# Causal masks by 64-row tiles, an earlier place for projection weights, and moved dequantisation steps

**Profile.** The page is one execution under the profiler, slowest core; times in us unless marked ns, Lnnn a source line. Parts: engine busy times, 40 slices in busy tenths (PEclk is TensorE's granted clock), DMA queues, the critical chain, the costliest instruction groups (busy, mean ns, idle before and its releaser), DMA issues.

```text
span 154.7 us, 2670 instructions; the slowest of 8 cores (153.5 to 154.7 us)
## 1 busy us (share of the span) xinstructions
PE 141.3 (91%) x1032; PEld 102.0 (66%) x1032; DVE 125.6 (81%) x172; ACT 118.0 (76%) x133; POOL 21.3 (14%) x40
## 2 busy tenths in 40 slices
PE   7999999999989899788699999999999999999950
PEld 7978777744556656332597876687668766887630
DVE  5436999865899999977798999999659599977682
ACT  3049891869999866899779999989999978792110
POOL 7400000303185073501100000000000000000000
PEclk9999999999999999999999999999999999999998
DMA  4899999999999998019854626650605430000011
GB/s 126 186 291 307 353 256 317 352 298 381 313 308 297 319 346 291 31 30 346 238 159 125 259 33 238 208 186 17 202 2 181 139 89 0 4 0 0 0 68 68
DMA packets 8795, 28.48 MB, mean 184 GB/s; under 512 B 1104, under 2 KB 1872, under 8 KB 8528
## 3 DMA queue, kind: packets, MB, share of 16 engines
q1 hardware_dynamic: 8784, 28.32, 58.3%
HBM read 27.79 MB, written 0.52 MB: 183 GB/s over the span
## 4 chain that ended last, share of the span: by engine, by line
PE 65%; DVE 20%; DMA 4%; issue 3%; POOL 2%; SPq 1%; ACT 1%; POOLq 0%; DVEq 0%
PE ps_s L720 30%; PE ps_o L728 13%; DVE red L437 8%; PE ps_s L642 7%; DMA wqk<-w_qk 4%; PE ps_o L688 4%; PE ps_x L621 2%; PE ps_o L629 2%; PE ps_x L699 2%; DVE stats L480 2%; PE ps_s L655 2%; POOL pt L374 2%; DVE w_a L162 1%; PE ps_x L613 1%; DVE y L507 1%
## 5 line engine op out<-in xcount | busy, mean ns | idle before, releaser
L136 ACT ACTIVATE side<-side 128x1536 f32<-128x1536 f32 (+3 forms) x63 | 64.7, 1046 | 0.2
L720 PE MATMUL ps_s<-xt,w_a 128*128 128x256 f32 (+1 forms) x144 | 25.6, 333 | 0.3 <-ACT xt L402 0.3
L720 PEld LDWEIGHTS ps_s<-xt,w_a 128*128 128x128 f32 x144 | 22.5, 191 | 4.8 <-issue 2.7
L374 POOL TENSOR_SCALAR_AFFINE_SELECT pt<-pt 128x512 f32<-128x512 f32 x16 | 12.5, 807 | 45.4 <-ACT pt L397 45.4
L397 ACT ACTIVATE pt<-ps_s 128x1536 f32<-128x1536 f32 x8 | 11.6, 1450 | 8.9 <-PE ps_s L642 8.9
L136 ACT ACTIVATE side<-w_a 128x768 f32<-128x768 int32 (+2 forms) x12 | 11.3, 942 | 8.2 <-DMA w_a<-q_codes 8.2
L151 DVE TENSOR_SCALAR side<-side 128x1536 f32<-128x1536 f32 (+3 forms) x21 | 15.3, 727 | 1.4 <-ACT side L136 1.3
L437 DVE TENSOR_REDUCE red<-ps_s 128x12 f32<-128x1536 f32 x8 | 14.0, 1755 | 2.2 <-PE ps_s L655 2.2
L720 PE MATMUL ps_s<-xt,w_c 128*128 128x256 f32 x64 | 14.5, 379 | 0.0
L720 PEld LDWEIGHTS ps_s<-xt,w_c 128*128 128x128 f32 x64 | 12.2, 190 | 3.4 <-issue 1.9
L158 DVE SCALAR_TENSOR_TENSOR w_a<-w_a,side 128x768 f32<-128x768 f32 (+2 forms) x12 | 13.2, 1102 | 0.2
(11 more groups left out here) (95 smaller groups left out, 222.5 us busy)
## 6 DMA issues: line engine op xcount, KB each, us to landing
scales<-absmax SPq DMA_DIRECT2D x9, 768.0 KB, 4.6
w_c<-q_codes SPq DMA_DIRECT2D x4, 768.0 KB, 13.5
w_a<-q_codes SPq DMA_DIRECT2D x7, 384.0 KB, 14.6
scales<-absmax SPq DMA_DIRECT2D x7, 384.0 KB, 15.4
w_a<-q_codes SPq DMA_DIRECT2D x3, 768.0 KB, 23.0
wqk<-w_qk SPq DMA_DIRECT2D x7, 256.0 KB, 8.1
w_d<-q_codes SPq DMA_DIRECT2D x2, 768.0 KB, 6.7
wv<-w_t SPq DMA_DIRECT2D x1, 1024.0 KB, 11.6
```

The source lines that it names most:

```text
L136: self.nc.scalar.activation(to, of, ACT.Prelu, bias=bias, scale=scale, alpha=slope).then_inc(self.bent[chain, n], 1)
L374: nc.gpsimd.affine_select(out=cut, in_=cut, compare_op=ALU.is_ge, fill=0.0, base=0, pattern=[[0, GROUP], [1, P]], channel_multiplier=-1).t ...
L720: done = nc.tensor.matmul(gate_up_bank(j)[:, matrix, cols], slots(j)[:, start:start + P], xt[:, k, cols], start=k == 0, stop=k == KT - 1)
```

**Timings so far.**

| what | value |
|---|---|
| median of 3 runs | 158.21 us (156.78 to 160.31) |
| profiled execution: its own time | 156.64 us |
| profiled execution: span of the slowest core | 154.7 us (cores 153.5 to 154.7) |
| granted TensorE clock, share of full | 0.988 to 0.998 |
| TensorE matmul busy | 141.3 us, 91% |
| VectorE busy | 125.6 us, 81% |
| ScalarE busy | 118.0 us, 76% |
| GpSimd busy | 21.3 us, 14% |

**Reference program.**

```python
q, k, v = (heads(x @ W.T + b) for W, b in ((Wq, bq), (Wk, bk), (Wv, bv)))   # x: 256 x 512 on a core
scores = where(causal, einsum('hqd,hkd->hqk', q, k) / sqrt(16), -inf)
x = layernorm(x + (softmax(scores) @ v) @ Wo.T + bo)
Wg, Wu, Wd = (NF4_CODE[codes] * absmax for codes, absmax in ...)            # 1792 hidden features
x = layernorm(x + (silu(x @ Wg.T) * (x @ Wu.T)) @ Wd.T)
```

**Patch.** The two mask tiles get three shifted copies, for diagonals displaced by -64, 0 and 64. A mask matmul then takes 64 rows of the array: rows 0 to 63 serve one head, rows 64 to 127 another, and each head's mask is put together from a matmul over all 128 columns of each diagonal block and one over the last 64. On SyncE's queue the codes of the units 0, 1 and 2 each come one weight transfer later. The step lists for ScalarE and VectorE are placed anew, with the same totals.

```diff
+HALF = P // 2
...
     'act': [
-        22, 5, 7, 6, 5, 0, 1, 1, 7, 2, 0, 1, 4, 4, 2, 3, 7, 0, 7, 0, 3, 6, 9, 0,
+        23, 6, 7, 4, 4, 1, 0, 1, 7, 3, 0, 1, 3, 3, 6, 1, 6, 1, 6, 2, 2, 15, 0, 0,
     ],
     'dve': [
-        0, 0, 0, 0, 1, 1, 0, 0, 0, 2, 0, 0, 0, 0, 0, 0, 1, 0, 2, 0, 0, 0, 0, 1, 0, 0, 0, 3, 0, 0, 0, 0, 5, 0,
-        0, 1, 0, 1, 1, 1, 1, 1, 4, 0, 3, 3, 2, 4, 2, 4, 4, 0, 5, 1, 5, 2, 4, 4,
+        0, 0, 0, 0, 0, 0, 0, 0, 0, 1, 0, 0, 0, 0, 0, 0, 1, 0, 1, 0, 2, 0, 0, 3, 0, 0, 0, 3, 0, 0, 0, 0, 5, 0,
+        0, 1, 0, 0, 2, 1, 1, 1, 4, 0, 4, 0, 6, 0, 5, 4, 2, 1, 5, 1, 3, 6, 1, 5,
     ],
...
-        ident_b = sb("ident_b", [P, P], BF16)
-        mask_q = sb("mask_q", [P, 2, P], BF16)
+        ident_b = sb("ident_b", [P, 3, P], BF16)
+        mask_q = sb("mask_q", [P, 3, 2, P], BF16)
...
             load_wqk(1)
+            load_wqk(2)
             deq.load_codes(sp, 0)
-            load_wqk(2)
+            load_wqk(3)
             deq.load_codes(sp, 1)
-            load_wqk(3)
+            load_wqk(4)
             deq.load_codes(sp, 2)
-            load_wqk(4)
             load_wqk(5)
...
-            nc.gpsimd.affine_select(out=ident_b[:], in_=ident_b[:], compare_op=ALU.not_equal, fill=1.0, base=0,
-                                    pattern=[[-1, P]], channel_multiplier=1).then_inc(mask_done, 1)
+            nc.gpsimd.affine_select(out=ident_b[:], in_=ident_b[:], compare_op=ALU.not_equal, fill=1.0, base=-HALF,
+                                    pattern=[[HALF, 3], [-1, P]], channel_multiplier=1).then_inc(mask_done, 1)
...
-                for r in range(GROUP):
-                    cut = quad[:, r].rearrange("p (b n) -> p b n", b=3)[:, 0:3:2]
-                    done = nc.tensor.matmul(cut, ident_b[:], mask_q[:], start=False, stop=True)
+                for n in range(2):
+                    for later in range(2):
+                        for half in range(2):
+                            rows, shift_of = slice(HALF * half, HALF * (half + 1)), later + 1 - half
+                            cut = quad[:, 2 * half + n].rearrange("p (b n) -> p b n", b=3)[:, 0:3:2, HALF * later:P]
+                            done = nc.tensor.matmul(cut, ident_b[rows, shift_of], mask_q[rows, shift_of, :, HALF * later:P],
+                                                    start=False, stop=later == 1)
```

More of the change, by code:

```diff
@@ L351, in _ @@
                                     pattern=[[-1, P]], channel_multiplier=1).then_inc(ident_done, 1)
-            nc.gpsimd.affine_select(out=ident_b[:], in_=ident_b[:], compare_op=ALU.not_equal, fill=1.0, base=0,
-                                    pattern=[[-1, P]], channel_multiplier=1).then_inc(mask_done, 1)
+            nc.gpsimd.affine_select(out=ident_b[:], in_=ident_b[:], compare_op=ALU.not_equal, fill=1.0, base=-HALF,
+                                    pattern=[[HALF, 3], [-1, P]], channel_multiplier=1).then_inc(mask_done, 1)
             for b in range(2):
-                nc.gpsimd.affine_select(out=mask_q[:, b], in_=mask_q[:, b], compare_op=ALU.is_ge, fill=MASKED, base=0,
-                                        pattern=[[-1, P]], channel_multiplier=1).then_inc(mask_done, 1)
+                nc.gpsimd.affine_select(out=mask_q[:, :, b], in_=mask_q[:, :, b], compare_op=ALU.is_ge, fill=MASKED,
+                                        base=-HALF, pattern=[[HALF, 3], [-1, P]],
+                                        channel_multiplier=1).then_inc(mask_done, 1)
             nc.gpsimd.memset(spread[:], 0.0).then_inc(ones_set, 1)
```

**Estimate beforehand.** Up to about 50 us TensorE and VectorE alternate on the score bank; from about 78 to 145 us TensorE bounds. Savings of 0.7 us from masks and 0.2 us from steps gave 0.9 us: 157.3 us, range 155.4 to 158.9 us.

**Outcome.** New time over old: 1.0083, so slower.

The changed kernel takes 159.05 us in the median of 16 runs (157.63 to 161.14), the kernel before 157.91 us in as many (156.76 to 161.25). The ratio is 1.0083, with a 95% interval of 1.0057 to 1.0108: slower by 0.8%, where 0.6% faster was forecast. The profiled execution took 159.58 us, its span is 157.6 us on core 6.

What follows compares the result with a forecast made beforehand.

Steps and rivals of the forecast that it cites:

- the sum, "on the path": Whole chain: masks lie on the path 5 times up to about 50 us; mask and step savings sum to 0.9 us.
- the masks: Score groups up to about 50 us: new masks take 0.42 us instead of 0.56, saving 0.7 us over five calls.
- the steps bring 0.2 us: First row maxima: moving a step or two away from them may give 0.2 us.
- late codes meet slack on ScalarE: Code transfers: codes come about 1 us later, with ScalarE's slack behind them.
- the feed-forward part gives nothing: From about 78 to 145 us: TensorE without a gap, 3.45 + 1.72 us a hidden tile; gains only by starting earlier.
- The strongest other way: Mask halves don't overlap, 0.28 us more in each of five calls; late codes delay steps by 0.7 us: 160.3 us.

**Why the prediction was wrong.**

The prediction was 157.3 us, 0.9 us faster, in a range of 155.4 to 158.9 us; the kernel took 159.05 us where the one before took 157.91 us, 1.14 us slower.

- **The main cause.** The new masks are 8 matmuls in a group instead of 4, 64 records more on TensorE with their weight loads. Everything behind them moves in the stream, so the borders of TensorE's instruction blocks, 256 records apart, come at an earlier point of the work, two of them now in the value matmuls. There TensorE uses up a block in some 8 us and stands still until the next has come: 8 holes of 0.38 to 1.51 us on five of eight cores, 0.9 us for each core on average. From the first value matmul to the first transpose of tokens, where the holes are, the changed kernel takes 31.40 us on average over the cores and the kernel before 30.37 us.
- **The step that failed.** It is the sum, "on the path": it priced durations and waits between engines and put the supply of instructions at nothing. That term was 1.03 us on average over the cores. The rest of the difference of 155.29 - 154.03 = 1.26 us between the two profiled executions is 0.32 us ahead of the first scores, which other kernels with the same start do not show in full (12.37 to 12.58 us, where the changed kernel had 12.69 us and the kernel before 12.37 us), and 0.08 us won between the first scores and the first value matmul.
- **What shows it.** With 64 other records taken out ahead (24 long warm-up matmuls for 56 short ones) the changed kernel has no holes, the stretch takes 30.36 us, and the ratio to the kernel before goes from 1.0083 to 0.9963 (0.9923 to 1.0002). The kernel before with nothing but 64 more records (each mask matmul split in two) has holes at the same records, of 0.88 to 1.11 us on three of six cores, and is slower, 1.0052 (1.0009 to 1.0095). The changed kernel with the old steps keeps the holes, up to 2.21 us; with the old masks it has none.
- **How the holes come.** A border costs nothing if TensorE reaches it late enough or waits there anyway. In the kernel before one border lay at scores that wait for VectorE, and TensorE reached the other, in the value matmuls, at 58.3 to 59.2 us, 2.4 to 3.2 us behind the start of the 16 KB packet that brings the block. On the four cores of the changed kernel with a packet at the same time (55.6 to 56.0 us), TensorE was there at 56.7 to 57.4 us, too early. In all 8 holes the next instruction starts 2.3 to 2.5 us after the start of the packet. This agrees with what the Trainium skill has in "Runtime: NRT & Kernel Launch", Instruction fetch mechanics: blocks of 16 KiB, or 256 instructions, fetched while the one before runs. The same section calls the cost of a border mostly hidden; here it was up to 1.51 us in the changed kernel, and the measurement decides.
- **What sets the start of the packet is open.** On three cores of the changed kernel it started at 53.0 to 53.2 us and there was no hole at the second border, on four others at 55.6 to 56.0 us, with a hole on each. The data queue held 98% of the transfer time on core 5 from 50 to 55.9 us. That the packet waits behind data is likely, and wasn't tried.
- **How much the order of transfers adds is open too.** The changed kernel with only the old order still has holes, but 3.0 us of them on eight cores instead of 7.3 us, and its cores with a granted clock of at least 0.975 average 154.3 us, where they average 155.2 us in the changed kernel and 154.2 us in the kernel before. The kernel before with 64 more records, also in the old order, averages 154.4 us. So 64 records with the old order cost less than with the new one, in runs that were not made side by side.
- **Right: the masks.** The forecast was 0.42 us for a group's new masks and 0.7 us saved in all. They take 0.44 us; the two halves of the rows do overlap. From the first scores to the first value matmul 14 of 16 cores of the two kernels with the old masks (the kernel before, and the changed kernel with them put back) take 30.62 us, and the cores of kernels with the new masks that wait for nothing take 29.98 us: 0.64 us saved. The way there was not as forecast. The chain no longer runs through the row maxima of 1.77 us but through the key or query projection of 1.92 us behind the masks, so each of the seven groups gains a little less than its masks, and not five of them all of it; that the total is so near is in part luck.
- **Wrong: the steps bring 0.2 us, and late codes meet slack on ScalarE.** On average over the cores the changed kernel has 0.56 us of waits and other delays on top of the 29.98 us, so that only 30.62 - 30.54 = 0.08 us is left of the masks' gain. With the old steps the mean is 30.24 us, so the new ones cost 0.3 us. ScalarE's list has 29 steps, no longer 27, ahead of the second exponential, behind codes that land at 28 to 31 us, and the scores waited for that exponential on four cores, 0.3 to 1.4 us.
- **Right: the feed-forward part gives nothing.** 3.45 + 1.72 us a tile, and 80.66 us after 80.67 us from its first transpose to the end.
- **The strongest other way came in a small part.** It was that the halves do not overlap and the masks take 0.84 us, which did not happen, and that late codes delay the steps by 0.7 us. Steps behind codes were late, by the 0.3 us above on average, and with the old order of transfers too.
- **Slowest core.** The time is that of the slowest of eight cores, and a loss that falls on some cores counts more in it than in their mean: in the profiled executions the cores of the changed kernel spread from 154.4 to 157.6 us, those of the kernel before from 153.5 to 154.7 us. Core 6, the slowest, had 1.4 us of wait for the exponential and 1.51 + 0.40 us of holes.

**What to carry to other kernels.**

A change that adds instructions to an engine, here TensorE, moves everything behind them against the borders of its instruction blocks. Where the engine issues short instructions densely for longer than a block lasts (some 8 us here), and transfers are busy, look for idle time that the profile puts down to "issue" inside a run of equal instructions, on every core and not on the slowest alone. Before giving such a change up, take as many instructions out elsewhere ahead of it (here the warm-up matmuls), or put the border where the engine waits anyway. And when a mean over cores hides what a part is worth, compare the cores that wait for nothing: here they showed 0.64 us of gain that the mean had at 0.08 us.

**What the runs showed of the hardware that was not expected.**

- TensorE can run dry of instructions in straight code: holes of 0.31 to 2.21 us in four kernels, always at record 955 or 1211 of its stream, counted from zero with waits and branches.
- From the start of a 16 KB instruction packet, whose own record lasts 0.9 to 1.2 us for these blocks, to the first instruction that had waited for it there were 2.2 to 2.6 us.
- 8 mask matmuls of 128 columns on all rows take 0.57 us, 4 of 256 columns 0.56 us: at this size the columns set the time, not the number.
- The 24 warm-up matmuls of 300 columns took 5.15 us, the 56 of 128 columns 6.1 us, for 7200 and 7168 columns.
